# The x of each batch gathered, and its output rows scattered, by indexed DMAs on GpSimd's queue

## The chip, the cores and the metric

One core of one Trainium2 chip. The metric is the device time of one execution in microseconds; the kernel before has a median of 787.27 us in three runs (786.83 to 799.78).

## The reference

A block of attention and a mixture of experts, each added to its input and normalised (x is 8 batches of 512 tokens with 128 channels, float32):

```python
x = _layernorm(x + attn(x, ...), axis=-1)
x = _layernorm(x + ffn(x, ...), axis=-1)
# attn: q, k, v = x @ qkv_w.T + qkv_b ; k and v normalised per head of 8 channels
kv = einsum('bhqd,bhqe->bhde', k, v) / Q * temperature + attn_bias
att = einsum('bhqd,bhde->bhqe', q, kv) + x
attn = gelu(att @ p1_w.T + p1_b) @ p2_w.T + p2_b + x
# ffn: 64 experts of 64 hidden units in 8 groups, best 4 groups, best 6 experts; one shared expert
routed = einsum('eti,ehi,te->th', silu(x @ eg) * (x @ eu), ed_w, comb)
ffn = shared + routed
```

Every token goes through all experts, weighed by `comb`, which is zero where an expert was not chosen.

## The kernel before, in words

The program is written engine by engine, with semaphores set by hand. The eight batches are worked one after the other; one batch is 512 tokens (T = 512) with the channels on the 128 partitions. The expert part of a batch has 33 steps (NS = 33), each for 128 hidden units: step 0 is the shared expert, steps 1 to 32 the routed ones. In a step TensorE makes gate and up (three matmuls each, because each float32 operand is split in a high and a low part), ScalarE applies silu to the gate, DVE multiplies it with up (`product`), GpSimd multiplies that with the weights `comb` (`scale`, line 800), ScalarE copies the high part (`hidden_hi`, line 592), DVE subtracts to get the low part (`hidden_lo`, line 901), and TensorE multiplies both with the down-projection into `y_ps` (`down`, lines 325 to 327). `down` of a step stands three steps behind its gate and up (LAG = 3) in TensorE's order; in step 32, the last of a batch, `down` of step 29 and `down` of step 30 stand side by side, ahead of the first gate of the next batch. The buffers of the chain are threefold (R = 3).

While the experts of batch b run, the attention of batch b + 1 is worked in between. Tables (`PE_AT`, `ACT_AT`, `DVE_AT`, `POOL_AT`) say behind which step each piece of it stands in the queue of each engine: AHEAD, AMID or BEHIND the work of the step. `split_x` of ScalarE reads x of the next batch at step 0, `add_x` of DVE is the last to read it, at step 16 (its semaphore is `s["att"]`). The router's choice on DVE stands at steps 28 to 32. Each engine executes its queue in order, so an instruction that waits holds up all behind it.

The output of a batch is finished during the next one: ScalarE squares at step 15 and copies y to `z_out` (line 613, which waits until the store before has landed, `s_store`), and `norm_2` at step 28 scales it (line 620, semaphore `s["zout"]`). After the last batch ScalarE and DVE scale half each (`s["zout"]`, `s["zhalf"]`).

All these transfers are direct DMAs on SyncE's queue: x of batch 0 and 1 in the prologue among the nine pieces of the expert weights, then, in a loop over the batches, `load_x(b + 1)` (line 294, behind `s["att"]`) and `store(b - 1)` (line 298, behind `s["zout"]`), each of 256 KB. GpSimd issues no DMA. In the prologue it subtracts to get the low parts of the nine weight pieces (`rest_piece`, line 804), and in the batches it does `scale` of steps 1 to 32 (1 to 31 in the last batch) and `rest_kn` behind step 10; batch 0 and the last batch are written out, the six between are a loop of two batches a turn.

Of the kernel before, what the change touches and what calls it, by code (L numbers as in the profile page):

```python
# [6 lines left out]
def post_ln_block(  # L7
# [31 lines left out]
    P = 128  # L39
# [22 lines left out]
    with ctx:  # L62
# [61 lines left out]
        xn_tok = kv_room[:, T:2 * T].rearrange("p (t c) -> p t c", c=C)  # L124
        held = sb("held", [P, 1])

        NK = NT * 2 * NH
# [56 lines left out]
        s_ones, s_mat, s_const = sem("ones_set"), sem("matrices_set"), sem("constants_set")  # L184
        s_setup = sem("setup_steps")
        s_b2 = sem("b2_centred")
        s_b2c = sem("b2c_copied")
# [60 lines left out]
        def kn_part(t, part):  # L248
# [23 lines left out]
        POOL_AT = dict(  # L272
            rest_kn=(10, BEHIND))
        DVE_AT = dict(
# [15 lines left out]
        @block.sync  # L290
        def _(sp):
            def load_x(n):
                wait(sp, s["att"], n)
                sp.dma_start(xt[:, :], x_t[n, :, :]).then_inc(s_x, 16)

            def store(b):
                sp.wait_ge(s["zout"], b + 1)
                sp.dma_start(out[b, :, :].rearrange("(t p) c -> p t c", p=P), z_out[:, :, :])\
                    .then_inc(s_store, 16)

            sp.dma_start(proj_f, proj).then_inc(s_proj, 16)
            sp.dma_start(xt[:, :], x_t[0, :, :]).then_inc(s_x, 16)
            for k, (m, part) in enumerate(PIECES):
                if k == len(PIECES) - 2:
                    load_x(1)
                if k >= 3:

                    sp.wait_ge(s_wlo, k - 2)
                sp.dma_start(stage[k % 3],
                             moe_w[m, :, part * PC * P:(part + 1) * PC * P]  # L310
                             .rearrange("p (j h) -> p j h", j=PC)).then_inc(s_stage[k % 3], 16)
            with sp.Fori(1, NB - 1) as b:
                load_x(b + 1)
                store(b - 1)
            store(NB - 2)
            sp.wait_ge(s["zhalf"], 1)
            store(NB - 1)
            sp.wait_ge(s_store, 16 * NB)

# [256 lines left out]
        def _(act):  # L576
# [26 lines left out]
            def square_y(b):  # L603
# [7 lines left out]
                last.then_inc(s["zsq"], 1)  # L611
                wait(act, s_store, 16 * b)
                act.copy(z_out[:, :, :].rearrange("p t c -> p (t c)"), A[2][:, :])\
# [11 lines left out]
            def split_x(n):  # L625
                act.wait_ge(s_x, 16 * n + 16)
                wait(act, s["p2p"], n)
                act.copy(x_hi[:, :], xt[:, :]).then_inc(s["xhi"], 1)
# [164 lines left out]
        def _(pool):  # L793
# [12 lines left out]
            def rest_kn(n):  # L806
                pool.wait_ge(s["knhi"], 2 * n + 1)
                t = slice(0, 2)
                rest(kn_part(t, 1), halves(t), kn_part(t, 0), s["knlo_p"])

            def batch(b, side, first, last):
                n = b + 1
                for step in range(NS):
# [4 lines left out]
                    if not last:  # L818
                        if POOL_AT["rest_kn"] == here:
                            rest_kn(n)  # L820

            def rest_piece(k):
# [28 lines left out]
                               fill=0.0, base=HD - 1, pattern=[[HD, NH], [0, HD]],  # L851
                               channel_multiplier=-1).then_inc(s_mat, 1)
            rest_piece(0)
            rest_piece(1)
# [3 lines left out]
            rest_piece(4)  # L858
            rest_piece(5)
            rest_piece(6)  # L860
            rest_piece(7)
            rest_piece(8)
            batch(0, 0, True, False)
            with pool.Fori(1, NB - 1, 2) as b:
                batch(b, 1, False, False)
                batch(b + 1, 0, False, False)
            batch(NB - 1, 1, False, True)

# [489 lines left out]
```

## Time and profile before

| | us |
|---|---|
| median of three runs | 787.27 |
| the runs | 786.83 to 799.78 |
| span of the profiled execution | 785.3 |

The profiled execution is known by its span, from the first to the last instruction; 2.0 us lie between it and the median of the runs. Positions in time below are microseconds from the start of this span. Busy shares are averages over the span; a busy TensorE is not TensorE at its peak. DMA-issuing instructions do not count as busy. The granted clock is the share of full speed that TensorE was given, with the two levels 1.2 and 2.4 GHz (0.5 and 1.0).

### The profile page before, as it was taken

Reading aid. Unit: us, or ns where it says so; the run is one execution under the profiler, and the core shown is the slowest. Engines: PE = TensorE matmul, PEld = TensorE weight load, DVE = VectorE, ACT = ScalarE, POOL = GpSimd, SP = SyncE. Lnnn points to the kernel's source line nnn. Section 1 sums busy time; section 2 is a strip of 40 time slices with the busy share of each in tenths; the row PEclk is TensorE's granted clock in tenths of the full one; section 3 lists DMA queues with packets and bytes.
Section 4 is the critical chain, followed back from the end, with each engine's and each line's share of the span. In section 5 each row is a group of like instructions: output and inputs, shape, how many; then the busy total and the mean of one; then the engine's idle time right before and its main releaser. Section 6 shows DMA issues by size and latency. Waiting matters only on the chain.

```text
span 785.3 us, 11495 instructions
## 1 busy us (share of the span) xinstructions
PE 696.3 (89%) x3049; PEld 542.0 (69%) x3049; DVE 657.6 (84%) x1268; ACT 428.3 (55%) x867; POOL 422.8 (54%) x287
## 2 busy tenths in 40 slices
PE   7669889898998889897998989978898979989994
PEld 6557667676776667675776767756676857768873
DVE  6888987989888988879879898879888898787675
ACT  4335457454765457554664547544575546645653
POOL 4535556546554565536564556534656455646662
PEclk8987999999999999999999999999999999999998
DMA  6320000000010000000001000000000000000000
GB/s 220 103 70 1 0 15 0 1 1 1 1 28 2 0 2 1 28 2 0 1 0 28 0 0 1 27 3 0 0 0 27 1 0 1 0 15 0 1 5 23
DMA packets 7159, 11.90 MB, mean 15 GB/s; under 512 B 576, under 2 KB 4672, under 8 KB 7104
## 3 DMA queue, kind: packets, MB, share of 16 engines
q1 hardware_dynamic: 6816, 11.04, 4.4%
q10 hardware_dynamic: 288, 0.30, 0.2%
q14 instruction: 42, 0.34, 0.2%
q8 instruction: 13, 0.21, 0.1%
HBM read 9.25 MB, written 2.10 MB: 14 GB/s over the span
## 4 chain that ended last, share of the span: by engine, by line
issue 56%; POOL 22%; DVE 9%; PE 9%; ACT 2%; POOLq 1%; DMA 1%; DVEq 0%; ACTq 0%; SPq 0%
POOL work L800 21%; DVE work L887 1%; POOL kn L804 1%; DVE tmp L946 1%; PE y_ps L325 1%; DMA xt<-x_t_in 1%; ACT hid_hi L592 1%; POOLq L796 1%; PE y_ps L326 1%; DVE left L1100 1%; PE y_ps L327 1%; PE up_ps L327 1%; PE gate_ps L325 1%; PE gate_ps L326 0%; PE up_ps L325 0%
## 5 line engine op out<-in xcount | busy, mean ns | idle before, releaser
L800 POOL TENSOR_TENSOR work<-work,comb 128x512 f32<-128x512 f32 x255 | 377.7, 1491 | 314.2 <-DVE work L887 290.3
L901 DVE TENSOR_TENSOR hid_lo<-work,hid_hi 128x512 fp32r<-128x512 f32 x264 | 260.8, 988 | 65.6 <-ACT hid_hi L592 64.5
L592 ACT CAST hid_hi<-work 128x512 fp32r<-128x512 f32 x264 | 164.2, 622 | 221.3 <-POOL work L800 215.3
L887 DVE TENSOR_TENSOR work<-work,up_ps 128x512 f32<-128x512 f32 x248 | 168.7, 680 | 20.7 <-ACT work L583 6.4
L583 ACT ACTIVATE work<-gate_ps 128x512 f32<-128x512 f32 x248 | 147.9, 596 | 42.3 <-PE gate_ps L327 41.5
L325 PE MATMUL y_ps<-hid_hi,moe_hi 128*128 128x512 f32 x264 | 111.1, 421 | 49.4 <-ACT hid_hi L592 47.2
L325 PEld LDWEIGHTS y_ps<-hid_hi,moe_hi 128*128 128x128 f32 x264 | 49.9, 189 | 84.1 <-ACT hid_hi L592 67.5
L327 PE MATMUL y_ps<-hid_hi,moe_lo 128*128 128x512 f32 x264 | 105.2, 399 | 0.0
L326 PE MATMUL y_ps<-hid_lo,moe_hi 128*128 128x512 f32 x264 | 104.7, 397 | 0.0
L325 PE MATMUL up_ps<-xn_hi,moe_hi 128*128 128x512 f32 x248 | 100.2, 404 | 4.5 <-DVE work L887 4.3
L325 PE MATMUL gate_ps<-xn_hi,moe_hi 128*128 128x512 f32 x248 | 99.0, 399 | 0.0
L326 PE MATMUL gate_ps<-xn_lo,moe_hi 128*128 128x512 f32 x248 | 98.1, 395 | 0.0
L326 PE MATMUL up_ps<-xn_lo,moe_hi 128*128 128x512 f32 x248 | 97.7, 394 | 0.0
L327 PE MATMUL up_ps<-xn_hi,moe_lo 128*128 128x512 f32 x248 | 97.5, 393 | 0.0
L327 PE MATMUL gate_ps<-xn_hi,moe_lo 128*128 128x512 f32 x248 | 97.3, 393 | 0.0
L325 PEld LDWEIGHTS up_ps<-xn_hi,moe_hi 128*128 128x128 f32 x248 | 46.7, 188 | 24.6 <-DVE work L887 15.3
L327 PEld LDWEIGHTS y_ps<-hid_hi,moe_lo 128*128 128x128 f32 x264 | 50.2, 190 | 11.9
L325 PEld LDWEIGHTS gate_ps<-xn_hi,moe_hi 128*128 128x128 f32 x248 | 47.2, 190 | 10.4
L327 PEld LDWEIGHTS gate_ps<-xn_hi,moe_lo 128*128 128x128 f32 x248 | 46.8, 189 | 10.7
L327 PEld LDWEIGHTS up_ps<-xn_hi,moe_lo 128*128 128x128 f32 x248 | 46.7, 188 | 10.6
L326 PEld LDWEIGHTS y_ps<-hid_lo,moe_hi 128*128 128x128 f32 x264 | 50.3, 190 | 5.5
L326 PEld LDWEIGHTS gate_ps<-xn_lo,moe_hi 128*128 128x128 f32 x248 | 46.9, 189 | 10.2
(179 smaller groups left out, 905.4 us busy)
## 6 DMA issues: line engine op xcount, KB each, us to landing
work<-moe_w_in SPq DMA_DIRECT2D x9, 704.0 KB, 4.1
xt<-x_t_in SPq DMA_DIRECT2D x8, 256.0 KB, 2.7
out<-z_out SPq DMA_DIRECT2D x8, 256.0 KB, 2.3
shared<-proj_in SPq DMA_DIRECT2D x1, 352.0 KB, 3.2
row<-rows_in ACTq DMA_DIRECT2D x1, 288.0 KB, 5.6
col<-cols_in ACTq DMA_DIRECT2D x1, 7.0 KB, 3.4
```

What stands on the lines that cost most here:

```text
L325: pe.matmul(out, w_hi, m_hi, start=start, stop=False)
L326: pe.matmul(out, w_hi, m_lo, start=False, stop=False)
L327: return pe.matmul(out, w_lo, m_hi, start=False, stop=stop)
L583: act.activation(silu[step % R], banks(side, step)[0][:, :], ACT.Silu)\
L592: act.copy(hid_hi[step % R][:, :], hid[step % R]).then_inc(s_hhi, 1)
L796: pool.wait_ge(s_prod, chunks_done(b, step))
L800: pool.tensor_tensor(hid[step % R], prod[step % R], comb[:, :], ALU.mult).then_inc(s_scaled, 1)
L804: pool.tensor_tensor(out, whole, hi, ALU.subtract).then_inc(done, 1)
L887: dve.tensor_tensor((hid if step == 0 else prod)[step % R], silu[step % R], banks(side, step)[1][:, :], ALU.mult).then_inc(s_prod, 1)
L901: dve.tensor_tensor(hid_lo[step % R][:, :], hid[step % R], hid_hi[step % R][:, :], ALU.subtract).then_inc(s_hlo, 1)
L946: last = dve.scalar_tensor_tensor(r, y, -0.5, y, ALU.mult, ALU.mult)
L1100: last = dve.match_replace(left[:, t, :], top[:, t, :], masked[:, t, :], 0.0)
```

## The change

Both transfers of the batches go to GpSimd's queue, as DMAs whose row numbers come from a table in memory. Two tables are filled in the prologue (`in_rows`, one column a batch; `out_rows`, one column for each of the four token blocks of a batch). `load_x(n)` is one DMA that gathers 128 rows of 2 KB; `store(b)` is four DMAs that each scatter 128 rows of 512 bytes. `load_x` stands behind `scale` of step 17, `store` behind `scale` of step 29, `load_x(1)` between two weight pieces of the prologue, and the last store at the end. The loop on GpSimd is written out. The direct load of x of batch 0 stays on SyncE, whose other work is the weights.

```diff
-            rest_kn=(10, BEHIND))
+            rest_kn=(10, BEHIND), load_x=(17, BEHIND), store=(29, BEHIND))
...
         def _(sp):
-            def load_x(n):
-                wait(sp, s["att"], n)
-                sp.dma_start(xt[:, :], x_t[n, :, :]).then_inc(s_x, 16)
-
-            def store(b):
-                sp.wait_ge(s["zout"], b + 1)
-                sp.dma_start(out[b, :, :].rearrange("(t p) c -> p t c", p=P), z_out[:, :, :])\
-                    .then_inc(s_store, 16)
...
-                if k == len(PIECES) - 2:
-                    load_x(1)
...
-            with sp.Fori(1, NB - 1) as b:
-                load_x(b + 1)
-                store(b - 1)
-            store(NB - 2)
-            sp.wait_ge(s["zhalf"], 1)
-            store(NB - 1)
-            sp.wait_ge(s_store, 16 * NB)
+            sp.wait_ge(s_store, 16 * NT * NB)
...
-                wait(act, s_store, 16 * b)
+                wait(act, s_store, 16 * NT * b)
...
             def split_x(n):
-                act.wait_ge(s_x, 16 * n + 16)
+                if isinstance(n, int) and n == 0:
+                    act.wait_ge(s_x, 16)
+                else:
+                    act.wait_ge(s_next, 16 * n)
...
+            x_rows = x_t.rearrange("n c t -> (n c) t")
+            o_rows = out.rearrange("b t c -> (b t) c")
+
+            def load_x(n):
+                wait(pool, s["att"], n)
+                pool.indirect_dma_start(
+                    xt[:, :], None, x_rows,
+                    bass.IndirectOffsetOnAxis(ap=in_rows[:, n:n + 1], axis=0)).then_inc(s_next, 16)
+
+            def store(b):
+                pool.wait_ge(s["zout"], b + 1)
+                if b == NB - 1:
+                    pool.wait_ge(s["zhalf"], 1)
+                for k in range(NT):
+                    row_of = out_rows[:, b * NT + k:b * NT + k + 1]
+                    pool.indirect_dma_start(
+                        o_rows, bass.IndirectOffsetOnAxis(ap=row_of, axis=0),
+                        z_out[:, k, :], None).then_inc(s_store, 16)
...
                     if not last:
                         if POOL_AT["rest_kn"] == here:
                             rest_kn(n)
+                        if POOL_AT["load_x"] == here and n + 1 < NB:
+                            load_x(n + 1)
+                    if POOL_AT["store"] == here and not first:
+                        store(b - 1)
...
+            pool.iota(in_rows[:, :], [[P, NB]], base=0, channel_multiplier=1).then_inc(s_rowid, 1)
+            pool.iota(out_rows[:, :], [[P, NB * NT]], base=0, channel_multiplier=1)\
+                .then_inc(s_rowid, 1)
...
             rest_piece(5)
+            pool.wait_ge(s_rowid, 2)
+            load_x(1)
             rest_piece(6)
...
-            batch(0, 0, True, False)
-            with pool.Fori(1, NB - 1, 2) as b:
-                batch(b, 1, False, False)
-                batch(b + 1, 0, False, False)
-            batch(NB - 1, 1, False, True)
+            for b in range(NB):
+                batch(b, b % 2, b == 0, b == NB - 1)
+            store(NB - 1)
```

GpSimd's queue before, from the middle of the prologue to the start of its loop (`moe_lo` is `rest_piece`, `kn` is `rest_kn`, `work<-work,comb` is `scale`):

```order
L804 TENSOR_TENSOR kn<-kv_room,kn 128x4x128
L804 TENSOR_TENSOR moe_lo<-work,moe_hi 128x1408 x7
L800 TENSOR_TENSOR work<-work,comb 128x512 x10
L804 TENSOR_TENSOR kn<-kv_room,kn 128x4x128
L800 TENSOR_TENSOR work<-work,comb 128x512 x22
L864 UNCONDITIONAL_BRANCH
L864 ISA
```

The same queue now, from the gather in the prologue to the first store, in batch 1:

```order
L806 DMA xt<-x_t_in,in_rows 128x512
L794 TENSOR_TENSOR moe_lo<-work,moe_hi 128x1408 x3
L790 TENSOR_TENSOR work<-work,comb 128x512 x10
L794 TENSOR_TENSOR kn<-kv_room,kn 128x4x128
L790 TENSOR_TENSOR work<-work,comb 128x512 x7
L806 DMA xt<-x_t_in,in_rows 128x512
L790 TENSOR_TENSOR work<-work,comb 128x512 x25
L794 TENSOR_TENSOR kn<-kv_room,kn 128x4x128
L790 TENSOR_TENSOR work<-work,comb 128x512 x7
L806 DMA xt<-x_t_in,in_rows 128x512
L790 TENSOR_TENSOR work<-work,comb 128x512 x12
L816 DMA out<-z_out,out_rows 4096x128 x4
```

A gather stands between `scale` of step 17 and of step 18, and four scatters stand between `scale` of step 29 and of step 30; the same four stand at this place in every batch from 1 to 7, and four more behind the last `scale` of the program.

SyncE's queue before, behind the weights (line 294 is `load_x`, line 298 `store`):

```order
L312 UNCONDITIONAL_BRANCH
L312 ISA
L294 ISA
L294 DMA xt<-x_t_in 128x512
L298 ISA
L298 DMA out<-z_out 128x4x128
L312 REGISTER_ALU
L312 COMPARE_AND_BRANCH
L298 DMA out<-z_out 128x4x128 x2
L62 UNCONDITIONAL_BRANCH
```

All of SyncE's queue now:

```order
L294 UNCONDITIONAL_BRANCH
L296 DMA shared<-proj_in 128x704
L297 DMA xt<-x_t_in 128x512
L302 DMA work<-moe_w_in 128x1408 x9
L62 UNCONDITIONAL_BRANCH
```

The loop with its loads and stores is gone from SyncE. The order of TensorE, DVE and ScalarE is as it was.

## Rows read from the trace of the kernel before

**Rows 1.** The page's first part: busy us (share of the span) xinstructions.

```profile
PE 696.3 (89%) x3049; PEld 542.0 (69%) x3049; DVE 657.6 (84%) x1268; ACT 428.3 (55%) x867; POOL 422.8 (54%) x287
```

**Rows 2.** The list of waits: who waited for whom, us in total, times, longest.

```profile
ACT hid_hi L592 <- POOL work L800: 215.3, 144, 2.7
...
PE y_ps L325 <- ACT hid_hi L592: 47.2, 46, 2.4
```

**Rows 3.** The page's DMA issues: operation xcount, KB each, median us to landing.

```profile
xt<-x_t_in SPq DMA_DIRECT2D x8, 256.0 KB, 2.7
out<-z_out SPq DMA_DIRECT2D x8, 256.0 KB, 2.3
```

**Rows 4.** Timeline of SyncE's queue (start us, duration us, engine, line, operation), a store.

```profile
413.58 0.41 SPq L298 DMA_DIRECT2D out<-z_out  x1
```

**Rows 5.** Timeline of GpSimd around the end of batch 3 (in brackets: idle before).

```profile
418.18 1.69 POOL L800 TENSOR_TENSOR work<-work,comb 128x512 f32<-128x512 f32 x1 [1.74 <-DVE work L887]
421.20 1.67 POOL L800 TENSOR_TENSOR work<-work,comb 128x512 f32<-128x512 f32 x1 [1.32 <-DVE work L887]
423.30 1.26 POOL L800 TENSOR_TENSOR work<-work,comb 128x512 f32<-128x512 f32 x1 [0.43 <-DVE work L887]
...
432.54 1.29 POOL L800 TENSOR_TENSOR work<-work,comb 128x512 f32<-128x512 f32 x1 [5.48 <-ACT comb L597]
```

**Rows 6.** Timeline of ScalarE, DVE and TensorE in the same stretch, step 30.

```profile
422.90 0.62 ACT L592 CAST hid_hi<-work 128x512 fp32r<-128x512 f32 x1 [1.88 <-POOL work L800]
...
423.56 1.55 DVE L901 TENSOR_TENSOR hid_lo<-work,hid_hi 128x512 fp32r<-128x512 f32 x1 [0.33 <-ACT hid_hi L592]
...
425.26 0.73 PE L325 MATMUL y_ps<-hid_hi,moe_hi 128*128 128x512 f32 x1 [2.40 <-ACT hid_hi L592]
```

**Rows 7.** Timeline of TensorE at the first and last such boundary, of GpSimd at the first.

```profile
242.67 0.47 PE L325 MATMUL y_ps<-hid_hi,moe_hi 128*128 128x512 f32 x1 [2.43 <-ACT hid_hi L592]
...
699.86 0.47 PE L325 MATMUL y_ps<-hid_hi,moe_hi 128*128 128x512 f32 x1 [2.43 <-ACT hid_hi L592]
...
249.08 1.31 POOL L800 TENSOR_TENSOR work<-work,comb 128x512 f32<-128x512 f32 x1 [4.58 <-ACT comb L597]
```

**Rows 8.** Windows: stretch, busy us of PE, PEld, DVE, ACT, POOL, granted clock, DMA.

```profile
242.70:246.10 3.40, 2.92 (x12) 2.14 (x13) 3.33 (x16) 1.56 (x3) 1.29 (x1) 1.00 0.02 5
333.00:336.40 3.40, 3.40 (x9) 2.62 (x10) 3.33 (x16) 1.19 (x3) 1.28 (x1) 0.52 0.02 5
...
609.60:613.00 3.40, 3.40 (x10) 2.65 (x9) 3.33 (x11) 1.11 (x2) 0.91 (x1) 0.50 0.00 0
...
53.20:66.80 13.60, 11.62 (x36) 9.78 (x37) 9.75 (x30) 7.52 (x12) 3.64 (x2) 0.50 0.00 0
```

**Rows 9.** Timeline of GpSimd, DVE and TensorE around step 18 of batch 3.

```profile
387.94 2.93 POOL L800 TENSOR_TENSOR work<-work,comb 128x512 f32<-128x512 f32 x2 [1.83 <-DVE work L887]
...
393.00 0.68 DVE L901 TENSOR_TENSOR hid_lo<-work,hid_hi 128x512 fp32r<-128x512 f32 x1
...
393.94 0.39 PE L325 MATMUL y_ps<-hid_hi,moe_hi 128*128 128x512 f32 x1
```

**Rows 10.** Timeline of GpSimd, DVE and SyncE's queue in the last batch and the tail.

```profile
765.68 2.94 POOL L800 TENSOR_TENSOR work<-work,comb 128x512 f32<-128x512 f32 x2 [1.88 <-DVE work L887]
...
772.21 1.10 DVE L901 TENSOR_TENSOR hid_lo<-work,hid_hi 128x512 fp32r<-128x512 f32 x1 [1.25 <-ACT hid_hi L592]
...
782.60 0.38 SPq L298 DMA_DIRECT2D out<-z_out  x1
```

**Rows 11.** Timeline of DVE and TensorE in the prologue.

```profile
49.34 3.04 DVE L946 SCALAR_TENSOR_TENSOR tmp<-rs 128x4 f32<-128x4 f32 x1
...
55.19 1.11 PE L448 MATMUL a_ps<-ident,kv_room 128*128 128x128 f32 x4 [6.31 <-ACT kv_room L673]
```

**Rows 12.** Timeline of DVE: the router's `sig` in the prologue and in batch 3.

```profile
61.71 0.29 DVE L1050 TENSOR_SCALAR sig<-th 128x256 f32<-128x256 f32 x1 [1.93 <-ACT th L683]
...
415.22 1.38 DVE L1050 TENSOR_SCALAR sig<-th 128x256 f32<-128x256 f32 x1
```

More of the change, by code:

```diff
@@ L125, in post_ln_block @@
         held = sb("held", [P, 1])
+        in_rows = sb("in_rows", [P, NB], i32)
+        out_rows = sb("out_rows", [P, NB * NT], i32)
         NK = NT * 2 * NH
@@ L185, in post_ln_block @@
         s_setup = sem("setup_steps")
+        s_rowid = sem("row_ids")
+        s_next = sem("next_x_in")
         s_b2 = sem("b2_centred")
```

## The prediction

> **What bounds the kernel now.** I read four things in order: which engine is busiest, who waits for whom, the run of one batch boundary on every engine, and the DMA issues. The busy times say TensorE, 89% of the span [rows 1]: the kernel is near its matmuls, so only a wait that ends on TensorE costs time. The list of waits says where these are: TensorE (its matmul into `y_ps`) waits for ScalarE's `hid_hi`, and ScalarE waits for GpSimd's product (`scale`) 144 times [rows 2]. So each expert step runs DVE product, GpSimd `scale`, ScalarE `hid_hi`, DVE `hid_lo`, TensorE down-projection, and GpSimd is in that chain. It has free time in sum, but what counts is when.
>
> The boundary of a batch shows it. Below, scale(k) is GpSimd's product of step k. scale(29) ends at 418.18 + 1.69 = 419.87 us, scale(30) starts at 421.20, scale(31) runs 423.30 to 424.56 [rows 5]. ScalarE takes scale(30) at 422.90, DVE's `hid_lo` of step 30 runs 423.56 to 425.11 (0.55 past the end of scale(31)), and at 425.26 TensorE starts the down-projection of step 30, having stood still for 2.40 us [rows 6]. This wait is there at all six ordinary boundaries, 2.43 us at the first and at the last [rows 7]. So a scale(30) that is late by more than the little that `hid_lo` gives back delays TensorE at once. That is where the change puts four of its DMAs.
>
> **What leaves.** The direct DMAs leave SyncE's queue. Their issue took 0.41 us there [rows 4], their landing 2.3 to 2.7 us from issue [rows 3], and nothing else in the batches waited on that queue, so their going earns nothing. Only the last store was on the path that ends the program.
>
> **What comes, and the price that the trace does not have.** GpSimd now issues 1 gather in the prologue, 6 behind scale(17) and 32 scatters: four behind scale(29) in each of batches 1 to 7 and four at the very end. While it makes the descriptors of one such DMA, the next instruction of its queue waits. Call that time D. Before has no DMA on this queue, so D is bounded: 0.41 us from below, what SyncE takes to issue the whole store [rows 4]; 2.7 us from above, a gather that holds the queue until its data has landed, by the landing of the same x [rows 3]. Between them lies what GpSimd's own software takes over one 128-row instruction, 1.29 us for a `scale` that nobody disturbs [rows 5]. It is the nearest row to work of this engine over 128 rows, and I take D = 1.29. The skill's page has a smaller figure: the Trainium skill, "DMA: Bandwidth & Descriptors", section "Latency and other measured facts", gives about 1 us to the first byte on GpSimd's path against 0.6 us on the other. As an estimate with D = 1.0 from that page, the sum below would come to about 812 us. No run here shows it yet.
>
> *Stores at the six ordinary boundaries (batches 1 to 6).* scale(30) starts at 419.87 + 4D, scale(31) follows directly; both take 1.29 and 1.26 undisturbed; `hid_lo` ends 0.55 behind and TensorE starts 0.15 later, as now [rows 5, 6]. That is 423.12 + 4D against 425.26: a delay of 4D - 2.14 = 3.02 us. DVE's products and the router stand behind that `hid_lo` in DVE's queue, so all that follows shifts with it, and as TensorE is the busiest engine I count no recovery. 6 x 3.02 = 18.1 us.
>
> *The clock behind these stalls.* Behind the 2.40 us stalls TensorE's granted clock is at the lower level (0.50 to 0.52, 1.2 GHz) for 3.4 us at four of the six boundaries, 333.0 being the first and 609.6 the last; behind the first boundary it stays at 1.00 [rows 8]. With 5.4 us of stall I expect all six to fall. A fall costs 0.9 us where there was none: the wait for `comb` behind it is 5.48 us with a fall and 4.58 without [rows 5, 7]. Two boundaries: 1.8 us. In the prologue, where TensorE had stood for 6.31 us [rows 11], the lower level lasted 13.6 us [rows 8]. For a longer low stretch I add half of what 3.4 us more at half speed lose (1.7 us), 0.85 at each of six, 5.1 us. Together 6.9 us; from 0 up to the rival below.
>
> *Last batch.* scale(29) ends at 765.68 + 2.94 = 768.62, `hid_lo` of step 30 ends now at 772.21 + 1.10 = 773.31 [rows 10]. By the same steps 768.62 + 4D + 1.29 + 1.26 + 0.55, a delay of 4D - 1.59 = 3.6 us.
>
> *Tail.* The last store is issued at 782.60 in 0.38 us [rows 10] and lands 2.3 us after its issue began [rows 3]. Now four DMAs stand one behind the other and the last lands, with the same 2.3 - 0.38 us behind its issue: 4D - 0.38 = 4.8 us.
>
> *Gathers behind scale(17).* scale(17) ends at 389.4 (half of the pair from 387.94); scale(18) then ends at 389.4 + 1.29 + 1.29 = 392.0, `hid_hi` needs 0.62, and `hid_lo` of step 18 starts at 393.00 anyway [rows 6, 9]. Cost 0; this cover is gone at D above 1.7. At D = 2.7, `hid_lo` would be about 1.5 us late, of which TensorE's 0.26 us of slack (393.68 to 393.94) covers a little: 6 x 1.3 = 7.7 us. The data has the 16 steps to the next batch to land.
>
> *Prologue.* The gather stands ahead of two long products of GpSimd, one of which held a DVE root step for 3.04 us (49.34), in a chain for which TensorE waits 6.31 us [rows 11]. The gather moves that product later by D, while DVE does some of the chain in the gap: between -2 and +1.3 us, I take +0.6. The row numbers (two iota) fall into time in which GpSimd is idle.
>
> Sum: 18.1 + 6.9 + 3.6 + 4.8 + 0 + 0.6 = 34.0 us. The profiled span of 785.3 becomes 819.3; the median of the runs stands 2.0 us above that span, so 787.3 + 34.0 = 821 us, 4.3% more.
>
> **Rivals.** *(a) Descriptors are made quickly: not slower.* With D = 0.41, 4D = 1.64 stays under the 2.14 us at the boundaries; last batch 0.1, tail 1.3, prologue 0.4 remain: 789 us. For it speaks that GpSimd stands idle for 1.74 and 1.32 us before the products of steps 29 and 30 [rows 5]; against it that its software needs 1.29 us for simple work. The total passes 2% (about what a measurement of this kernel can tell from no change) where D is about 0.8.
>
> *(b) Descriptors are slow, D = 2.7.* Boundaries 6 x 8.66 = 52.0, last batch 9.2, tail 10.4, gathers 7.7, clock 6.9, prologue -2: about 871 us. For it: an indexed DMA must read 128 row numbers, which no row here prices.
>
> *(c) The clock stays low longer.* If each boundary got the prologue's 13.6 us, it would lose (13.6 - 3.4)/2 = 5.1 us instead of 0.85: 821 + 25.5 = 847 us. Against it: the stalls of 2.4 us have 3.4 us of it at most, and TensorE is busy throughout behind a boundary [rows 8].
>
> *(d) DVE holds the descriptors up.* DVE's `sig` takes 1.38 us beside a GpSimd product and 0.29 us alone [rows 12], so the two exclude each other on some operations. If each DMA also waited for one DVE instruction of 0.68 us [rows 9], a store would take 2.7 us more: 6 x 2.7 + 2.7 = 18.9, about 840 us. It decides only if DVE runs such an operation while the DMAs are made; at the boundary it mostly does maxima and replacements. The rule beside it: the Trainium skill, "SBUF — State Buffer", section "SBUF: two separate sides", says that a DMA from GpSimd's queue starves while DVE runs an operation in a mode that takes both ports, since GpSimd cannot write its descriptors. The trace's 1.38 against 0.29 us agrees with an exclusive lock; that it reaches descriptors no run here shows.
>
> **How the numbers follow.** Forecast 0.60; (a) 0.16; (b) 0.12; (c) 0.06; (d) 0.04; a gain 0.02, since no step removes anything TensorE waits for. Of these only (a) is within 2%, and the others but the gain are slower by more: faster 0.02, same 0.16, slower 0.82. The range goes from a D of 0.7 with a third of the clock's term (boundaries 4.0, last batch 1.2, tail 2.4, prologue 0.4, clock 2.3: about 797 us) to a D of 2.2 (40.0, 7.2, 8.4, 0.6, 6.9 and 1.8 for the gathers: about 852 us): 797 to 852, which takes in (c) and (d) and leaves most of (a) and (b) out.
>
> **What would show it.** In the profile after: DMA issues on GpSimd's queue of about 1.3 us each; scale(30) starting some 5 us behind the end of scale(29) instead of 1.33; TensorE's wait for `hid_hi` at the six boundaries near 5.4 us instead of 2.4, the granted clock at the lower level behind all six; steps 18 to 21 as now; the last store's landing about 5 us later. If scale(30) still follows at 1.3 us, (a) holds and the forecast is wrong. If scale(30) is late and TensorE's wait is not longer, my chain is wrong.

## The result and the profile after

The changed kernel takes 831.75 us (median of 4 runs, 827.64 to 833.93), the kernel before 788.43 beside it: a ratio of 1.053, interval 1.048 to 1.058. Some executions of any of these kernels are slow (the 799.78 us of the kernel before is one, at a lower granted clock), and ratios and intervals are taken from the others, so they aren't quotients of the medians. It is slower by 43 us where 34 were forecast. The span of the profiled execution grows from 785.3 to 830.3 us, by 45.0.

First the page's busy times of the changed kernel, then two rows of its list of waits (columns as in [rows 2]), then the two rows of its DMA issues that are GpSimd's.

```profile
PE 712.3 (86%) x3049; PEld 551.9 (66%) x3049; DVE 662.4 (80%) x1268; ACT 427.9 (52%) x867; POOL 459.4 (55%) x328
```

```profile
ACT hid_hi L579 <- POOL work L790: 239.3, 141, 5.5
...
PE y_ps L312 <- ACT hid_hi L579: 67.1, 48, 5.5
```

```profile
out<-z_out,out_rows POOLq DMA_INDIRECT x32, 2.2
...
xt<-x_t_in,in_rows POOLq DMA_INDIRECT x7, 3.3
```

TensorE still has its 3049 matmuls. Its waits for `hid_hi` go from 47.2 to 67.1 us, the longest from 2.4 to 5.5 [rows 2]. A scatter lands 2.2 us after its start, where a store took 2.3 on SyncE's queue; a gather takes 3.3 where a load took 2.7 [rows 3], and it has 16 steps to land. So what grew is not the transfer but a wait behind GpSimd. Unlike the DMAs of SyncE, those of GpSimd are counted as busy by the page: its 36.6 us more are the 39 DMAs (about 1.0 us each) less some 3 us of shorter products.

The boundary of batch 3 in the changed kernel: the timeline of GpSimd, which answers to [rows 5], with the DMAs between scale(29) and scale(30). A scatter lasts 0.97 to 1.02 us, 1.23 where `hid_lo` of step 29 ran on DVE beside it, and 0.30 us lie between two.

```profile
434.85 1.67 POOL L790 TENSOR_TENSOR work<-work,comb 128x512 f32<-128x512 f32 x1 [1.73 <-DVE work L903]
436.69 1.02 POOL L816 DMA_INDIRECT out<-z_out,out_rows  x1 [0.16 <-issue]
438.01 1.23 POOL L816 DMA_INDIRECT out<-z_out,out_rows  x1 [0.30 <-issue]
439.55 0.97 POOL L816 DMA_INDIRECT out<-z_out,out_rows  x1 [0.30 <-issue]
440.82 0.97 POOL L816 DMA_INDIRECT out<-z_out,out_rows  x1 [0.30 <-issue]
441.82 2.49 POOL L790 TENSOR_TENSOR work<-work,comb 128x512 f32<-128x512 f32 x2
```

The timeline of ScalarE, DVE and TensorE there, which answers to [rows 6]:

```profile
443.12 0.62 ACT L579 CAST hid_hi<-work 128x512 fp32r<-128x512 f32 x1 [5.45 <-POOL work L790]
...
443.77 1.10 DVE L917 TENSOR_TENSOR hid_lo<-work,hid_hi 128x512 fp32r<-128x512 f32 x1 [3.87 <-ACT hid_hi L579]
...
445.02 0.77 PE L312 MATMUL y_ps<-hid_hi,moe_hi 128*128 128x512 f32 x1 [5.51 <-ACT hid_hi L579]
```

The chain reads from top to bottom: scale(30) starts 5.30 us behind the end of scale(29) instead of 1.33, `hid_hi` and `hid_lo` follow, TensorE stands for 5.51 us instead of 2.40. (The down-projection waits for both parts. Its row names `hid_hi`, which had ended at 443.74: TensorE starts 0.15 us behind the end of `hid_lo`, 443.77 + 1.10 = 444.87.) A place that the prediction had put at nothing is step 17 of the same batch, here in GpSimd's, DVE's and TensorE's timeline:

```profile
403.42 1.68 POOL L790 TENSOR_TENSOR work<-work,comb 128x512 f32<-128x512 f32 x1 [1.83 <-DVE work L903]
405.25 1.00 POOL L806 DMA_INDIRECT xt<-x_t_in,in_rows  x1
406.27 1.29 POOL L790 TENSOR_TENSOR work<-work,comb 128x512 f32<-128x512 f32 x1
...
405.78 2.34 DVE L917 TENSOR_TENSOR hid_lo<-work,hid_hi 128x512 fp32r<-128x512 f32 x1 [1.24 <-ACT hid_hi L579]
...
408.26 0.47 PE L312 MATMUL y_ps<-hid_hi,moe_hi 128*128 128x512 f32 x1 [0.83 <-ACT hid_hi L579]
```

`hid_lo` of step 17 starts in the middle of the gather, lasts 2.34 us and ends 0.56 us behind scale(18); TensorE has to wait 0.83 us for it. DVE's row of the same `hid_lo` in the kernel before:

```profile
390.32 1.10 DVE L901 TENSOR_TENSOR hid_lo<-work,hid_hi 128x512 fp32r<-128x512 f32 x1 [1.26 <-ACT hid_hi L592]
```

There it ended at 391.42, 0.55 us behind scale(18) too (390.87 [rows 9]), and still 0.31 us ahead of its down-projection. The gather makes scale(18) start 1.2 us later behind scale(17), `hid_lo` of step 17 ends 1.2 us later with it, and about 1.0 us of that reaches TensorE.

The places of the 45.0 us come from the start of each down-projection in the two traces, after less before, and where this difference grows (264 pairs). It grows at step 30 by 3.08, 2.55, 3.09, 2.54, 3.06 and 2.52 us in batches 1 to 6 (16.8 together) and by 3.6 in the last batch; at step 17 by 1.0 in each of six batches (6.2); behind the boundaries, nearly all of it in steps 31 and 32, by 8.6, of which 3.9 at the end of batch 2, where TensorE has a gap of 3.84 us that is called issue; in the prologue by 1.6. The rest is step 18 (0.9) and the last two steps of the last batch (0.6). At the last down-projection it is 38.3; the tail adds 6.7.

### The profile page after: what moved, and what is told of

The parts are those of the page before. It is cut to its first block, busy times and chain, and to the rows that moved or that the text cites. A ratio compares the mean times of both kernels' runs of the same rounds, so it can differ in the third digit from the quotient of the medians.

```text
span 830.3 us, 11264 instructions
## 1 busy us (share of the span) xinstructions
PE 712.3 (86%) x3049; PEld 551.9 (66%) x3049; DVE 662.4 (80%) x1268; ACT 427.9 (52%) x867; POOL 459.4 (55%) x328
## 4 chain that ended last, share of the span: by engine, by line
POOL 46%; issue 36%; PE 8%; DVE 7%; ACT 2%; DMA 1%; POOLq 1%; ACTq 0%; SPq 0%; DVEq 0%
POOL work L790 41%; POOL out L816 3%; POOL kn L794 1%; PE y_ps L312 1%; PE a_ps L312 1%; POOL xt L806 1%; PE y_ps L313 1%; PE y_ps L314 1%; DVE rs L966 1%; PE a_ps L314 1%; PE a_ps L313 1%; DMA xt<-x_t_in 1%; ACT hid_hi L579 1%; DVE tmp L962 1%; ACT comb L584 1%
## 5 line engine op out<-in xcount | busy, mean ns | idle before, releaser
L917 DVE TENSOR_TENSOR hid_lo<-work,hid_hi 128x512 fp32r<-128x512 f32 x264 | 264.4, 1001 | 87.2 <-ACT hid_hi L579 86.1
L312 PE MATMUL y_ps<-hid_hi,moe_hi 128*128 128x512 f32 x264 | 114.2, 433 | 68.7 <-ACT hid_hi L579 67.1
L314 PE MATMUL y_ps<-hid_hi,moe_lo 128*128 128x512 f32 x264 | 107.4, 407 | 0.0
L313 PE MATMUL y_ps<-hid_lo,moe_hi 128*128 128x512 f32 x264 | 107.3, 406 | 0.0
```

What stands on the lines that cost most here:

```text
L312: pe.matmul(out, w_hi, m_hi, start=start, stop=False)
L313: pe.matmul(out, w_hi, m_lo, start=False, stop=False)
L314: return pe.matmul(out, w_lo, m_hi, start=False, stop=stop)
L917: dve.tensor_tensor(hid_lo[step % R][:, :], hid[step % R], hid_hi[step % R][:, :], ALU.subtract).then_inc(s_hlo, 1)
```

## The experiments

Theory: what costs is GpSimd's time per DMA (1.29 us from one to the next) where a `scale` is due behind it. Rivals: the loop that is written out on GpSimd; GpSimd's time in sum, wherever it is spent; the queue or its data; and for step 17, the gather itself rather than the `scale` behind it. Only the profiled execution of a kernel has a trace. "Before" is the kernel before, run on the same chip with each group of kernels.

### One half of the change at a time

The stores go back to SyncE as the direct DMAs that they were (e1), or the loads (e2). Of e1 the core is, on SyncE and on GpSimd:

```diff
+            for b in range(NB):
+                store(b)
...
-                    if POOL_AT["store"] == here and not first:
-                        store(b - 1)
...
-            store(NB - 1)
```

> The stores go back to SyncE as direct DMAs; the seven gathers stay on GpSimd at their places. Theory (what costs is GpSimd's time ahead of scale(30), plus a hid_lo of step 17 that is held while a gather is made): the boundaries, their clock, the last batch and the tail come back, and there remain 6 x 1.03 us behind scale(17) and 1.6 us in the prologue: 788.4 + 6.2 + 1.6 = 796 us (795 to 798). Rival 1 (the written-out loop on GpSimd costs by itself, as the long gap of 3.84 us on TensorE at the turn of batch 2 might say): 800 us or more, with that gap still there. Rival 2 (the 1.03 us at step 17 is a consequence of the stores and not of the gather): 788 to 790 us.

> The loads of x go back to SyncE as direct DMAs; the 32 scatters stay on GpSimd. Theory: 831.8 - 6.2 - 1.6 = 824 us, with the step of 1.03 us at step 17 gone and the boundary stalls unchanged. Rival 2: 831 us. If gathers and scatters hinder each other on one queue, less than 822 us.

e1: 802.1 us (798.9 to 805.1), 1.012 of before (1.005 to 1.020), above the theory's 795 to 798. In its trace step 17 grows by 0.99 to 1.03 us in six batches and step 30 in none; the gap at the end of batch 2 is there too (3.74 us). So rival 2 falls. But rival 1, the written-out loop, had named 800 us and the gap, and both came: after this run it still stood. e2: 820.2 us, 1.033 (1.026 to 1.041). Step 17 no longer grows, step 30 grows by 3.06, 2.53, 3.07, 2.53, 3.06 and 2.51 as in the changed kernel, and there is no gap. The stores carry most of it, the gathers their 6 us. But 820.2 us is less than 822, the sign that was named for gathers and scatters hindering each other. The traces ask for no such hindrance: at the last down-projection e2 is 11.0 us ahead of the changed kernel, about what the gathers' steps 17 and 18 (7.1) and the gap (3.9) that it lacks make together.

### The price of a DMA, measured by itself

> The changed kernel with a row of measurements behind its last store, while all engines are idle (so the time grows by some 60 us, and only the trace counts): three gathers each of 128 rows of 2 KB, 128 rows of 512 bytes, 64 rows of 2 KB and 16 rows of 2 KB; two direct DMAs of 256 KB on GpSimd's queue; then ten subtractions of DVE beside (0) three gathers, (1) three gathers, with one operand in PSUM, (2) three products of GpSimd, (3) three gathers with a product of GpSimd behind each. Theory: a gather of 128 rows takes 1.0 us and 0.3 us to the next, whatever the size of a row; fewer rows take less, but not in proportion; DVE's subtraction of two operands in SBUF (0.7 us alone) is held to about 1.7 us when it begins while a gather is made (0), and not with one operand in PSUM (1). Rival (only GpSimd's product holds it, and the gather merely moves the product): in (0) every subtraction takes 0.7 us, in (2) and (3) it takes up to 1.3 us longer.

A row of DMAs on an idle chip, behind the last store. GpSimd's timeline: the first gathers of 128 rows of 2 KB, the first of 16 rows, a direct DMA, and three gathers beside DVE's subtractions of two operands in SBUF; last, one with an operand in PSUM.

```profile
823.82 0.98 POOL L896 DMA_INDIRECT work<-x_t_in,in_rows  x1 [1.54 <-DMA out<-z_out,out_rows]
825.11 0.96 POOL L896 DMA_INDIRECT work<-x_t_in,in_rows  x1 [0.30 <-issue]
...
840.97 0.87 POOL L896 DMA_INDIRECT work<-x_t_in,in_rows  x1 [2.09 <-DMA work<-x_t_in,in_rows]
...
845.84 0.60 POOL L911 DMA_DIRECT2D work<-x_t_in  x1 [1.70 <-DMA work<-x_t_in,in_rows]
...
850.28 1.03 POOL L896 DMA_INDIRECT work<-x_t_in,in_rows  x1 [0.59 <-issue]
851.62 1.45 POOL L896 DMA_INDIRECT work<-x_t_in,in_rows  x1 [0.30 <-issue]
...
859.21 0.95 POOL L896 DMA_INDIRECT work<-x_t_in,in_rows  x1 [0.30 <-issue]
```

128 rows of 2 KB, 128 rows of 512 bytes, 64 and 16 rows of 2 KB took 0.98, 0.94, 0.92 and 0.87 us (first of three each): nearly all of it is a price per DMA, not per row or byte. DVE's side, in the same run: a subtraction beside gathers alone, and one that starts at the end of a gather with a product directly behind it (GpSimd's rows under it).

```profile
851.54 0.69 DVE L1364 TENSOR_TENSOR hid_hi<-work 128x512 fp32r<-128x512 f32 x1
...
874.90 2.18 DVE L1364 TENSOR_TENSOR hid_lo<-work 128x512 fp32r<-128x512 f32 x1
...
875.25 1.28 POOL L921 TENSOR_TENSOR work<-comb,xt 128x512 f32<-128x512 f32 x1
```

The theory's second half falls here and the rival holds: beside gathers alone no subtraction takes more than 0.7 us, and it is the gather that gets longer (1.45). With a product behind the gather, the subtraction that had begun 0.35 us before the product is held until 0.55 us past the product's end (875.25 + 1.28 = 876.53, its own at 877.08).

### The same DMAs at other places

The four scatters behind scale(32) (e3), two behind scale(29) and two behind scale(32) (e9), and one behind each of scale(29) to scale(32) (e10):

```diff
-            rest_kn=(10, BEHIND), load_x=(17, BEHIND), store=(29, BEHIND))
+            rest_kn=(10, BEHIND), load_x=(17, BEHIND), store=(32, BEHIND))
```

```diff
-                    if POOL_AT["store"] == here and not first:
-                        store(b - 1)
+                    if step in (29, 32) and not first:
+                        store(b - 1, range(2) if step == 29 else range(2, 4))
```

```diff
+                    if step >= NS - NT and not first:
+                        store(b - 1, [step - (NS - NT)])
```

> The four scatters of a batch stand behind scale(32) instead of scale(29) (in the last batch, which has no scale(32) on GpSimd, behind scale(31)); nothing else changes. Behind scale(32) GpSimd idles 4.6 to 5.5 us for comb before, and four scatters need 4 x 1.29 = 5.2 us. Theory (place decides, not the sum of GpSimd's time): the boundary stalls (16.8), the clock behind them (8.6) and the last batch (4.3) go, and at most 0.6 us a boundary comes for scale(1): 831.8 - 29.7 = 802 us, to 806. Rival 1 (GpSimd's time in sum, or the data of the scatters, costs wherever it stands): 828 to 832 us. Rival 3 (DVE's operations for comb in step 32 are held while the scatters are made, as hid_lo of step 17 is): 1 to 4 us a boundary come back, 808 to 826 us.

> The changed kernel with two of the four scatters of a batch behind scale(29) and two behind scale(32). Theory (a threshold: a boundary gives nothing away until n DMAs take more than 2.14 us, n x 1.29 - 2.14): 0.4 us a boundary against 2.8 us with four, 1.0 us in the last batch against 3.6; so the wait of TensorE for hid_hi goes from 2.4 to 2.9 us, and the time is that with all four behind scale(32) (805) and 3 to 4 us: 809 us, 806 to 813. Rival 1 (the sum of GpSimd's time costs, so half of the scatters cost half): 1.4 us a boundary and more for the clock, 815 to 819 us.

> The changed kernel with one scatter behind each of scale(29), scale(30), scale(31) and scale(32) (in the last batch the fourth behind scale(31) too): the same DMAs in the same stretch, none directly behind another. Theory: scale(30) is not late (1.29 against 1.33 us of idle time), scale(31) is 0.7 us late and holds hid_lo of step 30 until 0.56 us behind its end, so 0.7 us a boundary instead of 2.8: about 808 us, 804 to 812. Rival (GpSimd's time in the stretch of the boundary counts, not the place in it): 828 to 832 us.

e3: 805.45 us (800.7 to 809.2), inside the theory's 802 to 806. Nothing grows at step 30 in any batch; the same 28 scatters of the batches cost next to nothing three steps later. Rival 1, the time in sum, falls. Rival 3 had named 808 to 826 us, and the profiled execution took 809.2; but in its trace steps 31 and 32 grow by 3.5 us or more only at the ends of batches 2 and 4, where TensorE has gaps of 4.24 and 3.67 us, and elsewhere by 0.9 at most, so rival 3 falls too. GpSimd's last scatter and scale(1) behind it at the end of batch 3 of e3, and TensorE's row of its list of waits:

```profile
444.08 0.97 POOL L816 DMA_INDIRECT out<-z_out,out_rows  x1 [0.30 <-issue]
445.06 1.31 POOL L790 TENSOR_TENSOR work<-work,comb 128x512 f32<-128x512 f32 x1
...
PE y_ps L312 <- ACT hid_hi L579: 47.0, 48, 2.4
```

e9: 811.9 us (809.4 to 814.9), 1.027 (1.021 to 1.032), inside the theory's range. Here the wait of TensorE and the two scatters ahead of it, in batch 3 of e9:

```profile
428.69 1.02 POOL L816 DMA_INDIRECT out<-z_out,out_rows  x1 [0.15 <-issue]
430.01 1.25 POOL L816 DMA_INDIRECT out<-z_out,out_rows  x1 [0.30 <-issue]
...
434.48 0.76 PE L312 MATMUL y_ps<-hid_hi,moe_hi 128*128 128x512 f32 x1 [2.95 <-ACT hid_hi L579]
```

2.95 us, where 2 x 1.29 - 2.14 = 0.44 on top of 2.40 lets one expect 2.84, against 5.51 with four. Step 30 grows by 0.53 us here and by 3.09 with four: half of the DMAs give away a sixth, so it is a threshold. In batches 2, 4 and 6 the wait was 2.46 to 2.48, less than expected, because these have more room: in the kernel before scale(30) starts 1.61 us behind scale(29) there (batch 4: 512.41 - 510.80), 1.33 in batches 1, 3 and 5. In the changed kernel the second scatter lasts 0.97 to 0.99 us there, 1.23 in the others; together that is the 0.53 us by which its boundaries differ. e10: 815.3 us (812.7 to 819.7), 1.031 (1.025 to 1.037), above the theory's 804 to 812 and far below the rival's 828. Its boundaries go as the theory says, step 30 grows by 0.78 to 0.81 us in all six batches, and DVE's row shows by what, scale(31) directly behind a scatter:

```profile
436.43 1.01 POOL L816 DMA_INDIRECT out<-z_out,out_rows  x1 [0.17 <-issue]
437.47 1.28 POOL L790 TENSOR_TENSOR work<-work,comb 128x512 f32<-128x512 f32 x1
...
436.95 2.35 DVE L917 TENSOR_TENSOR hid_lo<-work,hid_hi 128x512 fp32r<-128x512 f32 x1 [0.32 <-ACT hid_hi L579]
```

What it lies above comes in part from a gap of 4.3 us at the end of batch 2.

### What holds hid_lo of step 17

Both start from e1. In e5 GpSimd waits behind the gather until `hid_lo` of step 17 is done; in e6 the gather stands behind scale(28).

```diff
                             load_x(n + 1)
+                            pool.wait_ge(s_hlo, chunks_done(b, step))
```

```diff
-            rest_kn=(10, BEHIND), load_x=(17, BEHIND), store=(29, BEHIND))
+            rest_kn=(10, BEHIND), load_x=(28, BEHIND), store=(29, BEHIND))
```

> As the kernel with the stores on SyncE and the gathers on GpSimd (797.1 us span, 6.0 us of it behind step 17), with one wait more: behind each gather GpSimd waits until hid_lo of step 17 is done before it starts scale(18). In the row of measurements DVE's subtraction took 0.69 us beside gathers alone, and 2.18 us where a product of GpSimd stood directly behind the gather. Theory (it is scale(18) directly behind the gather that holds hid_lo of step 17, not the gather): hid_lo(17) takes 0.7 to 1.1 us instead of 2.3, TensorE's step behind scale(17) is at most 0.3 us instead of 1.0, and the time falls by 4 to 6 us. Rival (the gather itself holds it): hid_lo(17) stays above 1.1 us and the step at 1.0 us or more, as scale(18) is now later too.

> As the kernel with the stores on SyncE, with the gather behind scale(28) instead of scale(17), where GpSimd stood idle for 1.74 us before scale(29). Theory: the gather (1.0 us) ends before scale(29) is due, so no step behind it; what remains is the prologue's 1.5 us: 790 us, and up to 4.3 us more for each gap of TensorE at a turn of its loop (issue), of which the kernel before has some too. Rival (a gather costs 1 us of TensorE wherever it stands): the 6 us stay, 797 to 802 us, with a step at 28 or 29.

Timelines of GpSimd and DVE at step 17 of batch 3 in e5:

```profile
398.27 0.98 POOL L815 DMA_INDIRECT xt<-x_t_in,in_rows  x1
399.58 1.41 POOL L799 TENSOR_TENSOR work<-work,comb 128x512 f32<-128x512 f32 x1 [0.33 <-DVE hid_lo L924]
...
398.81 0.69 DVE L924 TENSOR_TENSOR hid_lo<-work,hid_hi 128x512 fp32r<-128x512 f32 x1 [1.24 <-ACT hid_hi L588]
...
399.87 1.67 DVE L1055 TENSOR_TENSOR q_lo<-shared,q_hi 128x512 fp32r<-128x512 f32 x1
```

`hid_lo` starts in the gather again and now takes 0.69 us: the gather doesn't hold it, scale(18) behind the gather did. In e1 the two steps grow by 1.0 and up to 0.2 us a batch, in e5 by 0.5 in all. The times don't show the gain clear of noise: the median is 797.05 us (795.5 to 802.8) where e1 had 802.1, but against the kernel before beside each that is 1.008 (1.004 to 1.012) and 1.012 (1.005 to 1.020), and the two profiled spans are 797.8 and 797.1 us, with other gaps and prologues. The step of 0.5 us stays at step 18, more than the 0.3 expected: the later scale(18) now holds DVE's `q_lo` for 1.67 us instead of 0.69. In e6 no step is left at 17 or at 28; its 796.15 us (788.1 to 800.5; 1.005, interval 1.0005 to 1.009) is above the theory's 790, which had allowed up to 4.3 us for each gap, and its trace has two gaps of TensorE at the ends of batches 2 and 4, 3.85 and 4.33 us.

### Direct DMAs on the same queue

The store is shown; `load_x` gets a direct DMA in the same way.

```diff
-                for k in range(NT):
-                    row_of = out_rows[:, b * NT + k:b * NT + k + 1]
-                    pool.indirect_dma_start(
-                        o_rows, bass.IndirectOffsetOnAxis(ap=row_of, axis=0),
-                        z_out[:, k, :], None).then_inc(s_store, 16)
+                pool.dma_start(out[b, :, :].rearrange("(t p) c -> p t c", p=P), z_out[:, :, :])\
+                    .then_inc(s_store, 16)
```

> The changed kernel with direct DMAs on GpSimd's queue in the place of the indexed ones: one of 256 KB for a store, one for a load, at the same places. In the row of measurements a direct DMA of 256 KB took GpSimd 0.60 us, an indexed one of 128 rows 0.95 to 1.0 us and 0.30 to the next. Theory (time of GpSimd ahead of scale(30)): scale(29) ends 1.33 us before scale(30) starts in the kernel before, so 0.6 us fit in: no boundary stall above 2.4 us. Left are the gathers' place (hid_lo(17) about 0.3 to 0.5 us later, 2 to 3 us in all), the prologue (1) and the tail (0.6): 791 to 795 us. Rival (the queue of GpSimd costs, whatever kind of DMA it is): 820 us or more.

799.45 us, 1.011 (1.004 to 1.019), above the theory's 791 to 795. The profiled execution is the shortest of the four, 795.05, and goes by the theory: no wait for `hid_hi` above 2.4 us, step 17 grows by 0.40 to 0.43 in six batches. GpSimd's store and scale(30) behind it, in batch 3, which waits for DVE's product as before:

```profile
424.92 0.80 POOL L812 DMA_DIRECT2D out<-z_out  x1
426.34 1.65 POOL L790 TENSOR_TENSOR work<-work,comb 128x512 f32<-128x512 f32 x1 [0.62 <-DVE work L898]
```

The other three executions lie 4 to 7 us higher, and no trace says by what. So GpSimd's queue as such is no cost of 40 us.

### The loop, and the gap at its turn

```diff
-            with pool.Fori(1, NB - 1, 2) as b:
-                batch(b, 1, False, False)
-                batch(b + 1, 0, False, False)
-            batch(NB - 1, 1, False, True)
+            for b in range(1, NB):
+                batch(b, b % 2, False, b == NB - 1)
```

> The kernel before, with GpSimd's loop over the batches written out as in the changed kernel, and no DMA moved. Theory: it costs nothing by itself, 787 to 792 us. Rival 1 (the written-out loop brings the gap of TensorE at a turn of its loop, 3.7 to 4.2 us each at up to three turns, with two instruction packets of 16 KB there): 792 to 800 us.

> The kernel before (its direct DMAs on SyncE as they were) with the loops over the batches of TensorE, ScalarE, DVE and GpSimd written out. It asks where the gap of TensorE at the end of batch 2 or 4 comes from, which shows in profiles with and without the change: 3.7 to 4.8 us of issue, with two instruction packets of 16 KB in it. Theory (it is the loop's turn: an engine fetches its loop again): the gap is in no execution, and the runs lie together at 786 to 789 us instead of 786 to 800. Rival (instructions have to be fetched in any case, so what leaves the turns comes back elsewhere): a median of 790 us or more, with gaps at other places.

e8, the kernel before with GpSimd's loop written out: 791.2 us (786.9 to 797.1), 1.002 (0.998 to 1.006), with one gap in its trace. The kernel before itself ran from 786 to 800 us beside these experiments. So rival 1 falls now: the written-out loop costs nothing clear of the noise, and the gap can't be charged to the change's DMAs, since e8 has one and moves none. (The one trace of the kernel before has no gap; that its longer executions have one isn't shown.) In e12 the loops of the other three engines are written out in the same way (`for b in range(1, NB - 1, 2)`). It takes 776.9 us (773.8 to 777.3), 0.981 of before (0.978 to 0.985): faster, though the interval leaves open whether by 2%. No gap is in its trace, as the theory said, but the gain is about 10 us more than it said. The gap in e8 (it stands at the first gate of the next batch), the wait at batch 3's boundary in e12, and the window behind that boundary in e12 (columns as in [rows 8]):

```profile
341.03 0.76 PE L325 MATMUL a_ps<-xn_hi,moe_hi 128*128 128x512 f32 x1 [4.67 <-issue]
```

```profile
423.07 0.47 PE L325 MATMUL y_ps<-hid_hi,moe_hi 128*128 128x512 f32 x1 [2.28 <-ACT hid_hi L592]
```

```profile
422.00:430.00 8.00, 6.45 (x32) 5.23 (x33) 7.17 (x21) 4.21 (x8) 2.31 (x3) 1.00 0.01 2
```

TensorE stands for 2.28 us instead of 2.40, its granted clock stays at 1.00 (2.4 GHz) behind the boundary where before it fell to 0.5 [rows 8], and from this boundary back to the one ahead a batch takes 88.9 us (423.07 - 334.19) instead of 92.3. Where the gain lies, the two traces say in part: in steps 31 and 32 e12 gains 2.6 and 2.5 us at the ends of batches 2 and 4, where the kernel before had the low clock and a turn of its loop, 0.9 at the ends of batches 3 and 5, where it had the low clock alone, and nothing at the ends of 1 and 6, where it had neither. That puts some 0.9 us on a low clock and some 1.6 on a turn. The rest of the 12.7 us gained from batch 0 on, 5.8 us, comes in small steps within the batches, and its cause is open.

### The change with its DMAs where GpSimd idles

```diff
-            rest_kn=(10, BEHIND), load_x=(17, BEHIND), store=(29, BEHIND))
+            rest_kn=(10, BEHIND), load_x=(28, BEHIND), store=(32, BEHIND))
...
-            load_x(1)
...
-            store(NB - 1)
```

> The changed kernel with the gathers behind scale(28) and the scatters behind scale(32), where GpSimd idles, and the two transfers at the ends on SyncE: x of batch 1 among the weights, and the last store. So 5 or 6 gathers and 28 scatters are still indexed DMAs of GpSimd. Theory: no step in a batch above 0.3 us but the loop-turn gaps of TensorE, and a tail as before (span ends 2.7 us behind the last store's issue): 788 to 797 us, the same as the kernel before within 1%. Rival (the DMAs cost something besides GpSimd's time at the wrong place): over 797 us.

794.1 us (790.4 to 799.4), 1.005 of before (1.002 to 1.008). Six gathers and 28 scatters are still there, and of the 43 us some 3 are left (794.1 against 791.0 beside it). GpSimd's and TensorE's rows around the end of batch 3:

```profile
429.83 1.29 POOL L798 TENSOR_TENSOR work<-work,comb 128x512 f32<-128x512 f32 x1 [1.22 <-DVE work L909]
431.26 1.01 POOL L824 DMA_INDIRECT out<-z_out,out_rows  x1
...
429.30 0.54 PE L320 MATMUL y_ps<-hid_hi,moe_hi 128*128 128x512 f32 x1 [2.44 <-ACT hid_hi L587]
```

In its trace only the gap at the end of batch 2 (4.57 us) and 0.7 us of the prologue remain. A rest of 0.2 to 0.8% against before is left by the interval; its cause wasn't isolated.

## Why the forecast was right, and which of its steps missed

*Price D, 1.29 us.* Right: 0.97 to 1.02 us for most scatters and 0.30 to the next (28 of the 32 last under 1.1 us). The Trainium skill ("DMA: Bandwidth & Descriptors", "Latency and other measured facts") gives about 1 us to the first byte on this path and puts it down to GpSimd's work; the 0.97 us that the instruction lasts agree with it. The sum by it, 812 us, came out 9 us lower, because the 0.30 us between two belong to the price as well. D was taken from a `scale`, and that the two agree is chance: the price hardly depends on the rows.

*Boundaries, 18.1 us.* Right in chain and nearly in size: 16.8, 3.06 at three and 2.54 at three. e9 and e3 show the formula's threshold, e10 its hold on `hid_lo`.

*Gathers, 0.* This step failed: they cost 6.2 us. It followed scale(18) to `hid_hi` of step 18, which does come in time (it ends at 408.2, `hid_lo` of step 18 starts at 409.70), and let scale(18) move without asking which other instruction's end moves with it. That is `hid_lo` of step 17, which ended 0.55 us behind scale(18) before as well; at the boundaries the prediction had used this very tie, between `hid_lo` of step 30 and scale(31). e4 and e5 show that scale(18) directly behind the gather is what holds it, not the gather.

*Clock, 6.9 us.* All six boundaries fell, as said. Windows of the changed kernel behind the boundaries of batches 2, 3 and 5, the others reading like the last two (columns as in [rows 8]):

```profile
341.70:355.40 13.70, 6.99 (x16) 5.07 (x17) 6.82 (x20) 3.45 (x6) 3.44 (x3) 0.50 0.04 11
444.10:450.90 6.80, 5.88 (x14) 4.67 (x15) 6.11 (x20) 2.38 (x5) 1.49 (x2) 0.50 0.01 2
635.30:642.10 6.80, 4.79 (x11) 3.81 (x12) 5.34 (x18) 3.36 (x6) 2.58 (x3) 0.50 0.01 2
```

The lower level (1.2 GHz) lasts 6.8 us at five of them, twice the 3.4 of before, and 13.7 at the one with the gap. The term was too large: without the gap's boundary the steps behind the stalls are 4.7 us, and in e2, which has no gap, about 3. The total of 8.6 came near the 6.9 only by the gap, which the prediction didn't have.

*Last batch, 3.6.* Right (3.6). *Tail, 4.8.* 6.7: three more DMAs made their 3.9 us, the clock some 0.5, the first scatter starts 0.57 us behind ScalarE's last scaling where SyncE's store started 0.08 behind it (0.5 more), and there is an end that the term lacked (1.8). The last scatter starts at 825.81 and lands 2.2 us later, at 828.0, but the span ends at 830.3. In e11, with that store on SyncE, it ends 2.7 us behind the store's start, as before. *Prologue, 0.6.* It grew by 1.6, but with no gather in the prologue by 0.7 (e8, e11), 2.1 (e2) and 2.6 (e12) as well; so the 1.6 can't be put down to the gather, and what it costs stays open.

```profile
825.81 0.96 POOL L816 DMA_INDIRECT out<-z_out,out_rows  x1 [0.30 <-issue]
```

*The sum.* 34.0 us were forecast and the trace grew by 45.0. Not in the sum were the steps 17 and 18 (7.1), the gap (3.9) and the last two steps (0.6); tail and prologue were 1.9 and 1.0 short; the clock's term was 2.2 and the boundaries' 1.3 too large.

*Rivals.* (a) and (b) fell with D; the 7.7 us for the gathers in (b) don't follow from the prediction's own steps, by which `hid_lo` of step 18 would be 1.0 us late (389.4 + 2.7 + 1.29 + 0.62 = 394.0 against 393.0) and not 1.5, some 4.5 us in all; (c) with the 6.8 us; the 13.7 us at one boundary went with the gap. (d) has a small true core: DVE's subtractions lengthen a gather from 0.96 to 1.45 us (e4), and those with an operand in PSUM don't (0.95). The Trainium skill, "SBUF — State Buffer", section "SBUF: two separate sides", counts a DVE operation with two SBUF inputs among those that exclude a GpSimd operation that reads SBUF. The measured direction is the same, at a price of 0.5 us and not of a starved queue. Only 4 of the 32 scatters met it (1.22 to 1.28 us, each beside a `hid_lo`), some 1 us in all instead of 18.9.

## What to carry to other kernels

Price an indexed DMA of GpSimd by the time of its queue (here 1.3 us each, whatever its size), and put it where the next instruction of that queue isn't yet due: without prologue, tail and the gap at the loop's turn, the trace grew by 32.8 us with these DMAs at one pair of places and by next to nothing at another (e11). Where a step is moved, ask not only whether its own consumer still starts in time, but also which instruction of another engine it now meets. And look at the turn of the loop before tuning inside it: writing the loops out gave 14 us in the median, more than these DMAs cost at their best places (3 us).

## What was not expected of the hardware

- A subtraction of DVE that begins in the last part of a gather is held through the product behind it (2.18 us in e4, 2.34 in the changed kernel), though its start lies 0.35 to 0.5 us ahead of the product's; with nothing or another gather behind, it takes 0.69. Where it is held, it ends 0.54 to 0.56 us behind the product.
- 16 rows and 128 rows of 2 KB cost GpSimd 0.87 and 0.98 us, a direct DMA of 256 KB 0.60 where SyncE took 0.41 [rows 4].
- TensorE has gaps of 3.7 to 4.8 us at a turn of its loop, once or twice in the trace of some kernels and not at all in others, with two instruction transfers of 16 KB beginning within 0.8 us of the gap's start. Each gap goes with nine more instruction transfers of 16 KB in the page of DMA queues: the rows below are of the kernel before, of the changed kernel (one gap) and of e6 (two gaps). All other runs fit: e2, e4, e7 and e9 have 13 and no gap, e1, e5, e8, e10 and e11 have 22 and one, e3 has 31 and two. Without loops (e12, 25 transfers) there is no gap, and from batch 2 on a batch takes 88.9 us from boundary to boundary where the kernel before took 90.3 to 92.3. What decides when the gap comes is open.

```profile
q8 instruction: 13, 0.21, 0.1%
...
q8 instruction: 22, 0.36, 0.2%
...
q8 instruction: 31, 0.51, 0.3%
```
